# The first stage's late output matmuls, one tile a step in batch 0 of the gated attention

### Which function is being tuned?

```python
x = x + jnp.tanh(g_xattn[0]) * _L0_xattn_ref(_layernorm(x), ctx_1024, ...)   # stage A
x = x + jnp.tanh(g_ffn[0])   * _L0_ffn_ref(_layernorm(x), ...)               # stage B
x = x + jnp.tanh(g_xattn[1]) * _L1_xattn_ref(_layernorm(x), ctx_1024, ...)   # stage C
x = x + jnp.tanh(g_ffn[1])   * _L1_ffn_ref(_layernorm(x), ...)               # stage D
```

```python
gm = one_hot(argmax(gates), EXPERTS) * gates
values = einsum('bhne,ehdk,bnd->bhnk', gm, value_experts, x)
attn = softmax(where(causal_mask, finfo.min, q @ k.T))
out = einsum('bhij,bhjk->bhik', attn, values)
out = einsum('bhne,ehkd,bhnk->bhnd', gm, output_experts, out).sum(axis=1)
```

### Which lines change?

The four tiles of the late output product leave their place ahead of step 0. Tile `i` is made in step 12 + `i`, behind the transposes of that step and ahead of the turning of tokens, the weighing or the gate logits; its update follows VectorE's copy of the probabilities in the same step. The tiles alternate between the two `XO` banks. Units 8 and 9 of the values no longer wait for the updates. GpSimd's last quarter of `pickers` waits for the fourth tile as before.

```diff
--- before.py
+++ after.py
@@ -961,22 +961,23 @@
                                              hit[:, t * HB:(t + 1) * HB, :].rearrange("p h e -> p (h e)"), ident[:, :])
                     last.then_inc(hit_turned.sem, 1)
 
-                def late_outputs():
-
-                    for g in range(A_.groups):
-                        eng.wait_ge(m["A.compacted"][g], 16 * A_.group * B)
-                    for t in range(QT):
-                        for kc in range(KC):
-                            last = eng.matmul(XO[t // 2][:, t % 2 * D:(t % 2 + 1) * D], late_whole[:, kc, t * P:(t + 1) * P],
-                                              late_w[:, kc, :], start=(kc == 0), stop=(kc == KC - 1))
-                        last.then_inc(late_made, 1)
+                def late_output(t):
+
+                    if t == 0:
+                        for g in range(A_.groups):
+                            eng.wait_ge(m["A.compacted"][g], 16 * A_.group * B)
+                        eng.wait_ge(val_scaled.sem, val_scaled.at(0, VU))
+                    if t >= 2:
+                        eng.wait_ge(late_added, t - 1)
+                    for kc in range(KC):
+                        last = eng.matmul(XO[t % 2][:, 0:D], late_whole[:, kc, t * P:(t + 1) * P], late_w[:, kc, :],
+                                          start=(kc == 0), stop=(kc == KC - 1))
+                    last.then_inc(late_made, 1)
 
                 def values(b, units):
 
                     for n in units:
                         h, t = VALUES[n]
-                        if b == 0 and n in (UP, UP + 1):
-                            eng.wait_ge(late_added, 2 * (n - UP) + 2)
                         if b == 0 and n >= UP + 3:
                             eng.wait_ge(val_scaled.sem, val_scaled.at(b, n - 2))
                         elif n >= 4 and (b or n < UP):
@@ -1078,7 +1079,6 @@
                 values(0, range(1, 2))
                 queries(0, 0)
                 values(0, range(2, UP))
-                late_outputs()
                 for b in range(B):
                     if b == 0:
                         turn_hits(b)
@@ -1096,6 +1096,8 @@
                         c = 2 * (t * QT + i)
                         if b == 0 and UP + c < VU:
                             values(b, range(UP + c, UP + c + 2))
+                        elif b == 0:
+                            late_output(i)
                         if b:
                             choose(b - 1, c + 1)
                             experts(b - 1, c)
@@ -1322,13 +1324,12 @@
                         eng.wait_ge(sp_used.sem, sp_used.at(b - 1, GE))
                     eng.tensor_tensor(spread[:, c % NG, :], PB, onT[b % 2][:, c // EB, :], ALU.mult).then_inc(sp_ready.sem, 1)
 
-                def late_update():
-
-                    for t in range(QT):
-                        eng.wait_ge(late_made, t // 2 * 2 + 2)
-                        xt = x[:, (B - 1) * QT + t, :]
-                        eng.scalar_tensor_tensor(out=xt, in0=XO[t // 2][:, t % 2 * D:(t % 2 + 1) * D], scalar=late_gate,
-                                                 in1=xt, op0=ALU.mult, op1=ALU.add).then_inc(late_added, 1)
+                def late_update(t):
+
+                    eng.wait_ge(late_made, t + 1)
+                    xt = x[:, (B - 1) * QT + t, :]
+                    eng.scalar_tensor_tensor(out=xt, in0=XO[t % 2][:, 0:D], scalar=late_gate, in1=xt,
+                                             op0=ALU.mult, op1=ALU.add).then_inc(late_added, 1)
 
                 def update(b):
                     eng.wait_ge(sp_used.sem, sp_used.at(b, GE))
@@ -1348,7 +1349,6 @@
                         values(b, QT, VU)
                     else:
                         values(b, 0, UP)
-                        late_update()
                     done = []
                     for t, i, qt, n in steps(b):
                         if b < B - 1 and 0 <= t * QT + i - 2 < norm.parts:
@@ -1368,6 +1368,8 @@
                         done.append((t, qt, n))
                         if b == 0 and UP + c < VU:
                             values(b, UP + c, UP + c + 2)
+                        elif b == 0:
+                            late_update(i)
                         if b and c + 2 < GE:
                             spread_out(b - 1, c + 2)
                     gate_probs(b, *done[-1])
```

### Where does the old version spend its time?

How to read it: one execution, slowest core, us unless ns; L and a number is a source line. 1 busy time by engine, 2 the same in 40 slices (tenths; PEclk the granted TensorE clock), 3 DMA queues, 4 the chain that set the end, 5 groups by cost and what they waited for, 6 DMA issues and landing times. The chain is left out here.

```text
span 2267.7 us, 45821 instructions
## 1 busy us (share of the span) xinstructions
PE 2191.4 (97%) x18276; PEld 1472.7 (65%) x18276; DVE 1692.4 (75%) x4590; ACT 882.8 (39%) x2022; POOL 118.2 (5%) x128
## 2 busy tenths in 40 slices
PE   7999998999999999998999999999989999999998
PEld 3555554445755755775555555556678989898997
DVE  6888885867567566545887787877598888989895
ACT  5887883331322311402655555556322122111210
POOL 4541401000000000000000000000000000000000
PEclk9999999999999999999999999999999999999999
DMA  5111003000000003001000000001200000000000
GB/s 176 24 38 46 22 15 153 1 1 0 1 1 0 1 1 112 1 1 49 1 1 1 1 1 1 1 1 57 92 3 1 2 11 2 2 11 1 2 11 10
DMA packets 24163, 48.64 MB, mean 21 GB/s; under 512 B 5008, under 2 KB 13456, under 8 KB 22928
## 3 DMA queue, kind: packets, MB, share of 16 engines
q1 hardware_dynamic: 23952, 45.71, 6.0%
HBM read 37.57 MB, written 2.10 MB: 17 GB/s over the span
## 5 line engine op out<-in xcount | busy, mean ns | idle before, releaser
L2274 PE MATMUL banks<-work,big 128*128 128x128 f32 x2048 | 253.2, 278 | 2.0 <-PEq L371 1.3
L598 ACT ACTIVATE work<-banks,work 128x512 f32<-128x512 f32 x256 | 174.8, 687 | 198.1 <-DVE work L722 197.9
L2274 PEld LDWEIGHTS banks<-work,big 128*128 128x128 f32 x2048 | 246.6, 193 | 7.5 <-issue 3.2
L1068 PE MATMUL banks<-big,work 128*128 128x256 f32 x1024 | 241.3, 380 | 0.0
L2367 ACT ACTIVATE work<-banks 128x512 f32<-128x512 f32 x128 | 76.5, 597 | 403.6 <-PE banks L2274 400.2
L992 PE MATMUL banks<-big,work 128*128 128x512 f32 x512 | 228.4, 600 | 1.5 <-DMA big<-in_B_val 1.5
L1068 PEld LDWEIGHTS banks<-big,work 128*128 128x128 f32 x1024 | 195.6, 191 | 33.5 <-issue 1.9
L1876 ACT ACTIVATE work<-work 128x512 f32<-128x512 f32 x256 | 181.0, 711 | 0.0
L992 PEld LDWEIGHTS banks<-big,work 128*128 128x128 f32 x512 | 96.3, 191 | 116.1 <-issue 112.6
L722 DVE TENSOR_REDUCE work<-banks 128x2 f32<-128x1024 f32 x128 | 150.5, 1218 | 7.2 <-PE banks L454 7.1
L1289 DVE CUSTOM_DVE_ANT_0 work<-banks,work 128x512 f32<-128x512 f32 (+3 forms) x128 | 57.6, 488 | 120.1 <-PE banks L1008 117.6
(11 more groups left out here) (250 smaller groups left out, 3841.9 us busy)
## 6 DMA issues: line engine op xcount, KB each, us to landing
work<-work SPq DMA_DIRECT2D x152, 32.0 KB, 2.0
big<-in_bias SPq DMA_DIRECT2D x16, 256.0 KB, 5.1
big<-in_B_val SPq DMA_DIRECT2D x8, 512.0 KB, 6.8
big<-in_B_out SPq DMA_DIRECT2D x1, 4096.0 KB, 18.9
big<-in_D_downT SPq DMA_DIRECT2D x4, 1024.0 KB, 5.4
big<-in_D_up SPq DMA_DIRECT2D x1, 4096.0 KB, 15.3
wc<-in_ctxT SPq DMA_DIRECT2D x1, 2048.0 KB, 7.6
wab<-in_L_ffn_w_q SPq DMA_DIRECT2D x1, 2048.0 KB, 9.4
```

The lines of the kernel that those rows point to most:

```text
L598: eng.activation(prob[:, n % NS * PAIR + j, :], SB[n % 2][:, j, :], ACT.Exp, bias=low[:, n % NS, j:j + 1], accum_out=rowsum[:, n % NS, j:j ...
L1068: last = eng.matmul(XO[qt // 2][:, qt % 2 * D:(qt % 2 + 1) * D], spread[:, c % NG, qt * P:(qt + 1) * P], w_out[:, c, :], start=False, stop ...
L2274: last = eng.matmul(HP[n % 2][:, q * P:(q + 1) * P], down[:, (n * NJ + q) * KC + kc, :], xnT[par][:, kc, :], start=(kc == 0), stop=(kc == ...
```

### How long did it take before?

| | |
|---|---|
| time, median of 3 runs | 2263.27 us (2262.25 to 2264.74) |
| the profiled execution, its own time | 2269.79 us |
| its span | 2267.7 us |
| PE busy (TensorE matmul) | 2191.4 us, 97% |
| DVE busy (VectorE) | 1692.4 us, 75% |
| ACT busy (ScalarE) | 882.8 us, 39% |
| mean granted TensorE clock | 0.988 |
| late output matmuls (L970) | 16 in the trace, first 389.0 us, last 392.2 us |
| late token updates (L1330) | 4, 0.48 us each, two in a row 0.87 us |
| pickers, last quarter (L901, GpSimd) | 1.04 us, from 392.66 us |

### Faster or slower?

New time over old: 0.9977, so close to no change.

The changed kernel takes 2258.53 us (median of 12 executions, 2256.99 to 2266.2), and the kernel before, timed beside it, 2264.26 us (12 executions, 2262.25 to 2269.77). The ratio is 0.9977 with a 95% interval of 0.9969 to 0.9985: by the ratio 5.2 us less, with 3.4 to 7.0 us inside the interval (the two medians differ by 5.7 us). When the changed kernel was timed again with a newer set of the kernel before it took 2258.58 us against 2265.29 us, ratio 0.997 (0.996 to 0.9981).

A forecast was written before the change was run, and what follows sets the result against it. TensorE, busy 97% of the span, was taken to bound the kernel. 3.1 us saved less 1.3 us given back is 1.8 us, up to 3.5 us with the clock; 2263.3 - 2.9 = 2260.4 us, range 2257.6 to 2263.2 us.

The forecast's parts named there:

- The second case: Clock stays at its upper level behind the idle stretch: 3.5 us saved instead of 1.8 us, at somewhat more than even odds.
- Taking the late product away ahead of step 0: Ahead of step 0: removing 3.62 us of late matmuls lets the first scores start 3.1 us earlier.
- VectorE's scaling of value unit 7: Ahead of step 0: the first scores also wait for this scaling, so the removed 3.62 us come off only as 3.1 us.
- VectorE's update of tile 0: Steps 12 and 13: it stands ahead of the copy the weighing waits for, so the weighing starts 0.4 us later.
- Tiles 2 and 3: Steps 14 and 15: they find little idle TensorE room, and what follows the gate logits moves by about 0.9 us.
- The clock: Weighing behind the idle stretch: tiles 0 and 1 may keep the upper clock, saving another 1.7 us, somewhat above even odds.
- The strongest way to a slower kernel: Gaps left in steps 12 to 15 lower the clock elsewhere, losing some 6 us; slower by over 0.2% had chance 0.04.

### Why was the prediction right, and which term was too small?

The forecast was 2260.4 us, 2.9 us below the kernel before, with a range of 2257.6 to 2263.2 us; the time was 2258.53 us. The direction and the range held. The saving came out larger than forecast, 5.2 us by the ratio, and faster by over 0.2%, which is what the ratio 0.9977 says (its interval, 0.9969 to 0.9985, reaches to the other side), had been given a chance of only 0.14. The forecast was a mean of two cases: 2261.5 us if the clock does nothing and 2259.8 us if it stays at its upper level. The second case came, and the saving was still 1.7 us above its 3.5 us.

The main cause of the measured outcome has two parts. First, the late product's sixteen matmuls were taken out of a place where TensorE had no idle time, which started the scores of step 0 2.94 us earlier. Second, half of them now fill the stretch of steps 12 and 13 in which TensorE idles and, left unfilled, is followed by the lower clock: the weighing (the product of the probabilities with the values) in step 13 takes 2.4 us in both traces of the changed kernel and 4.0 to 4.5 us in all seven traces without work in that stretch. Putting eight useless matmuls alone into this stretch of the kernel before made it 2.3 us faster by its ratio (interval 0.2 to 4.3 us).

- Taking the late product away ahead of step 0 was to save 3.1 us, and it saved 2.94 us: after VectorE begins to scale value unit 7 the scores start 0.84 us later, where it was 3.78 us. The forecast that VectorE's scaling of value unit 7 would hold back the scores was right, to a wait of 0.44 us.
- VectorE's update of tile 0 was to delay the weighing by 0.4 us, and did: it starts 6.87 us after the scores of step 12 in the changed kernel and 6.49 us in the one before, 0.38 us.
- Tiles 2 and 3 were to find little room and cost 0.9 us: from the start of the one weighing to that of the next it is 14.07 us, against 13.34 us with the useless matmuls alone, in which steps 14 and 15 have no tiles. That is 0.73 us. Together 1.1 us are given back, where 1.3 us were forecast.
- The clock was to give 1.7 us more, at somewhat more than even odds: this is the term that was mis-sized. It came in both traces of the changed kernel and in that with the useless matmuls. And it is worth more than the one trace of before showed. Over six executions with the same unfilled batch 0, the time from the first scores to the last weighing was 91.9 to 93.6 us, against 90.23 us filled: 1.7 to 3.3 us, 2.3 us on average. The largest is the slowest execution of the kernel with nothing at all in place of the late product. In it the clock fell a second time, over the values of the next batch behind the weighing (5.35 us, and 3.70 us in the trace of before). Over eleven executions that kernel took 2259.42 us in the median, not measurably less than with the product computed (2258.53 us).
- The strongest way to a slower kernel was that the gaps left in steps 12 to 15 lower the clock elsewhere in them. It did not come: in both traces of the changed kernel all stretches of 4 us from 460 to 480 us stand at a granted clock of 1.00. (Its price was added up wrong: 1.8 us saved and 6 us lost give 2267.5 us, not 2267.9 us.)

The sum by these numbers is 2.9 + 2.3 - 1.1 = 4.1 us, inside the interval of the first measurement (3.4 to 7.0 us) and a little under that of the second (4.3 to 9.1 us for the ratio 0.997). What is over is 1.1 to 2.7 us. The granted clocks of whole executions point to where it comes from. They average 0.9906 in 58 executions of the kernel before and 0.9922 in 19 of the changed one, a difference of 0.0016 (0.0008 to 0.0024 inside the interval). Executions of one and the same kernel that differ by 0.001 in the granted clock differ by 1.6 to 2.3 us, by straight lines through the clocks and times of these executions. By these two numbers the clock gave 2.6 to 3.7 us over the whole kernel, which is an estimate, and with it the sum is 4.4 to 5.5 us. So some 0.3 to 1.4 us of the clock's gain would lie outside batch 0. Where is not shown, and the noise of the clock's mean is as large as that.

Nor can two single traces show it. Stages C and D, whose instructions are untouched, take between 1219.8 and 1224.8 us from execution to execution. In the two traces of the changed kernel 3.0 of their 4.6 us of difference lie in the first transposes and products of stage C, where the clock is low in one (0.61 and 0.54 in two stretches of 4 us) and 1.00 in the other. The start of step 0, behind stage A, differs by up to 6.3 us between executions with the same instructions ahead of it. Whether the change moves these averages was not settled: dense extra work of 0.9, 1.7 and 2.6 us behind batch 0 gave ratios of 1.0002, 0.9999 and 1.0003, each within about 2 us.

The Trainium skill, TensorE: Matmul & The Clock Gate, in "Part 1: The HAM clock gate", says that the gate sets the rate by how busy the PE has recently been and that its K, the pulses passed out of eight, is 4 or 8 only. The traces agree: over a slow weighing (4.53 us, with two matmuls added behind batch 0) a whole stretch of 4 us stands at 0.50, the weighing behind the idle stretch takes 1.7 times as long as the one behind busy time (4.04 and 2.37 us), and filling the stretch takes this away. The same section says that the gate's window is free-running, so that one kernel measures differently from run to run. The products at the start of stage C, 3.78 us in one execution of the changed kernel and 1.98 us in the other, agree with that too.

### What carries over to other kernels?

Work moved out of a saturated stretch into idle time can be worth more than its own length, where TensorE's idle time is followed by the lower clock. So look at the granted clock behind the idle stretch before pricing the move, and price it from more than one trace, since the time lost differs by execution. The cheapest test is useless matmuls in the idle stretch alone: if the kernel gets faster, real work can go there, as tiles 0 and 1 did here, while with all four tiles in the last step, behind the stretch, most of the gain was gone (ratio 0.9992). And never subtract two spans to see what a change did: of 11.6 us between the two first traces 3.5 us lay where the change acts. The time of a profiled execution belongs beside its trace, as it can be the slowest of its kernel.

### What did the runs show of the hardware?

Leaving out sixteen matmuls and four updates made the kernel not measurably faster than moving them: 2259.42 against 2258.53 us, with intervals that would still allow a gain of about 2 us. The clock fell at the weighing although no single idle stretch of TensorE ahead of it was longer than 1.36 us. The order of the program does not alone fix where it falls: the start of stage C ran at the lower clock in one of the two traces of the changed kernel, and behind the same weighing one execution of six went to the lower clock a second time.
